# Slots for the extra VectorE work, and per-group waits of the K squares, in a distance-attention kernel

## What was changed

Two things. The K and Q squares of both engines wait for the evacuations of the two groups that they read (2i+2 of the pair's 24) instead of all 12 (GpSimd) or of nothing but the row sums (ScalarE). And the rule that set the slots of the groups from a first slot is replaced by tables: of first slots, of evacuations, of V's turns and placements, and of the two parts of `hi_lo`, which stood in one slot (81). The slots of K and Q stay as they were. Groups of G move by at most one slot; those of V start at 76, 85, 88, 95, 98, 106, 109, 116 (before: 75, 85, 90, 95, 100, 105, 110, 115), and V's banks from the second group on are swapped.

```diff
--- before.py
+++ after.py
@@ -207,19 +207,18 @@
             return "G", gi - 12
         return "V", gi - 16
 
-    def first_slot(gi):
-        if gi < 12:
-            return 4 * gi
-        if gi < 16:
-            return 51 + 6 * (gi - 12)
-        return 75 if gi == 16 else 85 + 5 * (gi - 17)
+    FIRST = [4 * i for i in range(12)] + [51, 58, 64, 70] + [76, 85, 88, 95, 98, 106, 109, 116]
+    EVAC = [4 * i + 4 for i in range(12)] + [55, 61, 67, 73] + [79, 88, 91, 98, 101, 109, 112, 119]
+    TURN = [82, 91, 94, 101, 104, 112, 115, 122]
+    PLACE = [83, 92, 95, 103, 105, 113, 116, 123]
+    HILO = [81, 82]
 
     def bank_of(gi):
         if gi < 12:
             return gi % 2
-        return 1 if gi < 17 else gi % 2
-
-    START = {first_slot(gi): gi for gi in range(GPP)}
+        return 1 if gi < 16 else (gi + 1) % 2
+
+    START = {FIRST[gi]: gi for gi in range(GPP)}
 
     def sync_prog(sync):
         sync.dma_start(out=cst[:], in_=cst_h).then_inc(s_cst, 16)
@@ -352,8 +351,6 @@
                 tensor.wait_ge(s_wvg, 16 * (q + 1))
                 tensor.wait_ge(s_ppf, done + gi)
             elif gi == 17:
-                tensor.wait_ge(s_v, 8 * (q - 1) + 1)
-            elif gi == 18:
                 tensor.wait_ge(s_hl, 2 * q + 2)
             else:
                 tensor.wait_ge(s_v, 8 * (q - 1) + gi - 17)
@@ -381,8 +378,8 @@
                     tensor.wait_ge(s_ppf, GPP * (q - 1) + 11)
                 tensor.wait_ge(s_ksq, 12 + 6 * (q - 1) + m // 2 + 1)
                 rowsum(ppb[0], m, m)
-            gi = START.get(j - 6)
-            if gi is not None and gi >= 16:
+            if j in TURN:
+                gi = 16 + TURN.index(j)
                 tensor.wait_ge(s_ppf, GPP * (q - 1) + gi + 1)
                 turn_v(ppb[bank_of(gi)])
 
@@ -488,16 +485,18 @@
                 out=Vs[q % 2][:, n * 768:(n + 1) * 768].rearrange("p (t k e) -> p t k e", k=3, e=64)[:, :, 0:3:2, :],
                 in_=src.bitcast(BF16)[:, 0:512].rearrange("p (t k e) -> p t k e", k=2, e=64)).then_inc(s_v, 1)
 
-        def hi_lo(q, src):
-            vector.wait_ge(s_ksum, 12 * (q + 1))
-            if q >= 1:
-                vector.wait_ge(s_kq[0], 96 * q)
-                vector.wait_ge(s_kq[1], 96 * q)
-            vector.tensor_scalar(out=hl[:, 0:512], in0=src[0:24, :], scalar1=cst[0:24, 3:4], scalar2=None,
-                                 op0=ALU.mult).then_inc(s_hl, 1)
-            vector.wait_ge(s_hl, 2 * q + 1)
-            vector.scalar_tensor_tensor(out=hl[:, 512:1024], in0=src[0:24, :], scalar=cst[0:24, 3:4],
-                                        in1=hl[:, 0:512], op0=ALU.mult, op1=ALU.subtract).then_inc(s_hl, 1)
+        def hi_lo(q, src, part):
+            if part == 0:
+                vector.wait_ge(s_ksum, 12 * (q + 1))
+                if q >= 1:
+                    vector.wait_ge(s_kq[0], 96 * q)
+                    vector.wait_ge(s_kq[1], 96 * q)
+                vector.tensor_scalar(out=hl[:, 0:512], in0=src[0:24, :], scalar1=cst[0:24, 3:4], scalar2=None,
+                                     op0=ALU.mult).then_inc(s_hl, 1)
+            else:
+                vector.wait_ge(s_hl, 2 * q + 1)
+                vector.scalar_tensor_tensor(out=hl[:, 512:1024], in0=src[0:24, :], scalar=cst[0:24, 3:4],
+                                            in1=hl[:, 0:512], op0=ALU.mult, op1=ALU.subtract).then_inc(s_hl, 1)
 
         for i in range(2):
             vector.memset(Vs[i][:].rearrange("p (t c) -> p t c", c=192)[:, :, 64:128], 1.0).then_inc(s_ms, 1)
@@ -517,7 +516,8 @@
                 vector.wait_ge(s_cst, 64)
                 vector.tensor_scalar(out=bq2[:], in0=bias[:, 1:2], scalar1=-2.0, scalar2=None,
                                      op0=ALU.mult).then_inc(s_bq, 1)
-        hi_lo(0, pA[0])
+        hi_lo(0, pA[0], 0)
+        hi_lo(0, pA[0], 1)
 
         def second(u):
             vector.wait_ge(s_p1, u + 1)
@@ -526,24 +526,21 @@
                                         in1=pS[u % 2][:], op0=ALU.add, op1=ALU.mult).then_inc(s_p2, 1)
 
         def splice(q, j):
-            gi = START.get(j - 4)
-            if gi is not None and gi < 12:
+            if j in EVAC:
+                gi = EVAC.index(j)
                 if gi == 0:
                     vector.wait_ge(s_kq[0], 96 * q)
                     vector.wait_ge(s_kq[1], 96 * q)
-                evac(q, gi, ppb[bank_of(gi)])
-            gi = START.get(j - 3)
-            if gi is not None and gi >= 12:
                 if gi > 16:
                     vector.wait_ge(s_vt, 8 * q + gi - 16)
                 evac(q, gi, ppb[bank_of(gi)])
-            gi = START.get(j - 7)
-            if gi is not None and gi >= 16:
-                if gi == 16:
+            if j in PLACE:
+                n = PLACE.index(j)
+                if n == 0:
                     vector.wait_ge(s_av, UPP * (q - 1))
-                place_v(q, gi - 16, ppb[bank_of(gi)])
-            if j == 81:
-                hi_lo(q, ppb[0])
+                place_v(q, n, ppb[bank_of(16 + n)])
+            if j in HILO:
+                hi_lo(q, ppb[0], HILO.index(j))
 
         def normalise(n, step):
             h, qc = n // 4, n % 4
@@ -661,6 +658,7 @@
                               func=AF.Abs_reciprocal_sqrt).then_inc(s_p1, 1)
 
         def k_square(q, i):
+            scalar.wait_ge(s_ppf, GPP * (q - 1) + 2 * i + 2)
             scalar.wait_ge(s_ksum, 12 * q + 2 * i)
             scalar.activation(out=sq[:], in_=st[:, i * 1024:(i + 1) * 1024], func=AF.Square).then_inc(s_ksq, 1)
 
@@ -724,7 +722,7 @@
         gpsimd.dma_start(out=Wvg[:], in_=wvg_h[1]).then_inc(s_wvg, 16)
 
         def k_square(q, i):
-            gpsimd.wait_ge(s_ppf, GPP * (q - 1) + 12)
+            gpsimd.wait_ge(s_ppf, GPP * (q - 1) + 2 * i + 2)
             if i == 0:
                 gpsimd.wait_ge(s_kq[0], 96 * q)
                 gpsimd.wait_ge(s_kq[1], 96 * q)
```

## The computation

```python
def attn(X, W_in, b_in, W_out, b_out):            # 16 heads, Q, K, V, G of 64 each
    P = (X @ W_in + b_in).reshape(b, t, 16, 256).transpose(2, 0, 1, 3)
    Q, K, V, G = split(P, 4, axis=-1)
    d2 = sum(Q*Q)[..., :, None] + sum(K*K)[..., None, :] - 2 * Q @ K.T
    W = (1e-4 + sqrt(max(d2, 0))) ** -2
    W = W / (1e-4 + W.sum(-1, keepdims=True))
    return heads_joined(G * (W @ V)) @ W_out + b_out
x = X + attn(layernorm(X), ...)                   # X is 4 x 4096 x 1024
y = x + layernorm(x) @ sign(W_ffn).T
```

## The kernel as it stood

| | |
|---|---|
| time, median of 3 runs | 2349.02 us (2341.62 to 2376.63) |
| the profiled execution | 2345.01 us |
| its span, slowest core (7) | 2343.3 us |
| spans of the 8 cores | 2330.9 to 2343.3 us |
| mean granted TensorE clock, core 7 | 0.873 of full speed |
| busy: TensorE, VectorE, ScalarE, GpSimd | 1852.1, 1681.1, 2068.4, 2006.7 us |

### One profiled run, no edit

One profiled execution on the slowest core, in us unless ns is written; L12 is line 12 of the kernel. 1 busy time (PEld: TensorE's weight loads), 2 busy tenths in 40 slices (PEclk: granted clock), 3 DMA queues, 4 the chain that ended last, 5 costly groups with the idle time before them and its releaser, 6 DMA issues.

```text
span 2343.3 us, 28569 instructions; the slowest of 8 cores (2330.9 to 2343.3 us)
## 1 busy us (share of the span) xinstructions
PE 1852.1 (79%) x6976; PEld 629.0 (27%) x6976; DVE 1681.1 (72%) x1703; ACT 2068.4 (88%) x2270; POOL 2006.7 (86%) x1094
## 2 busy tenths in 40 slices
PE   4867878777777878777777778777787788999898
PEld 2322222222222222222222222222222222222244
DVE  8657677767776777767776777767776777676666
ACT  3578999989998999989998999989998999999711
POOL 0178999989998999989998999989998999999840
PEclk9979988999899987999899988999999986555699
DMA  6410101010010101010000101010000005000212
GB/s 180 136 38 1 23 1 24 1 23 1 1 23 1 23 1 23 1 23 1 5 20 1 23 1 24 1 23 1 15 10 1 14 1 149 37 1 1 90 64 81
DMA packets 16013, 63.63 MB, mean 27 GB/s; under 512 B 2800, under 2 KB 3184, under 8 KB 14576
## 3 DMA queue, kind: packets, MB, share of 16 engines
q1 hardware_dynamic: 13408, 51.33, 7.5%
q0 software_dynamic: 2448, 10.49, 2.7%
HBM read 50.93 MB, written 8.39 MB: 25 GB/s over the span
## 4 chain that ended last, share of the span: by engine, by line
ACT 39%; issue 28%; PE 23%; DVE 7%; POOL 1%; ACTq 1%; DMA 1%; DVEq 0%; SPq 0%; POOLq 0%
ACT yr L660 20%; ACT yr L670 17%; PE pS L334 6%; DVE yr L525 4%; PE pA L405 4%; PE pp L276 4%; PE pS L427 2%; PE pp L450 2%; PE pp L286 2%; ACT sE L680 1%; POOL wr L739 1%; POOL sq L733 1%; ACTq L655 1%; DVE bns L510 0%; ACT sq L665 0%
## 5 line engine op out<-in xcount | busy, mean ns | idle before, releaser
L739 POOL TENSOR_TENSOR wr<-yr 128x1024 bf16<-128x1024 f32 x1024 | 1907.2, 1890 | 80.4 <-ACT yr L670 74.7
L525 DVE SCALAR_TENSOR_TENSOR yr<-yr,pS 128x1024 f32<-128x1024 f32 x1024 | 1249.4, 1221 | 577.7 <-ACT yr L660 571.0
L660 ACT ACTIVATE yr<-pS 128x1024 f32<-128x1024 f32 x1024 | 1067.2, 1042 | 97.6 <-PE pS L334 94.4
L670 ACT ACTIVATE yr<-yr 128x1024 f32<-128x1024 f32 x1024 | 1104.7, 1079 | 7.1 <-DVE yr L525 5.8
L334 PE MATMUL pS<-Qh,Kh 68*128 68x512 bf16 x2048 | 711.5, 433 | 399.5 <-DVE yr L525 382.7
L405 PE MATMUL pA<-wr,Vs 128*128 128x512 bf16 x2048 | 712.5, 434 | 1.1 <-POOL wr L739 1.1
L334 PEld LDWEIGHTS pS<-Qh,Kh 68*128 68x128 bf16 x2048 | 153.2, 101 | 912.7 <-issue 889.7
L405 PEld LDWEIGHTS pA<-wr,Vs 128*128 128x128 bf16 x2048 | 211.8, 108 | 361.4 <-issue 202.5
L276 PE MATMUL pp<-XnT,Wkq 128*128 128x512 bf16 x768 | 239.5, 403 | 2.9 <-ACT XnT L644 2.9
L276 PE MATMUL pp<-XnT,Wvg 128*128 128x512 bf16 x768 | 235.1, 417 | 0.8 <-ACT Vs L629 0.8
L286 PE MATMUL pp<-sq,esum 128*24 128x512 f32 x168 | 97.2, 663 | 41.6 <-POOL sq L733 41.6
(11 more groups left out here) (55 smaller groups left out, 677.1 us busy)
## 6 DMA issues: line engine op xcount, KB each, us to landing
xst<-x SPq DMA_DIRECT2D x32, 512.0 KB, 4.3
Kh<-st SPq DMA_DIRECT2D x16, 512.0 KB
xt<-x SPq DMA_DIRECT2D x16, 512.0 KB, 11.7
y<-xt SPq DMA_DIRECT2D x16, 512.0 KB, 2.6
Wkq<-w_kq POOLq DMA_DIRECT2D x8, 512.0 KB, 5.2
Wvg<-w_vg POOLq DMA_DIRECT2D x8, 512.0 KB, 5.2
Qh<-st SPq DMA_DIRECT2D x16, 256.0 KB
wffn<-w_ffn SPq DMA_DIRECT2D x1, 4096.0 KB, 24.9
```

The lines of the kernel that those rows point to most:

```text
L525: vector.scalar_tensor_tensor(out=yr[:, o:o + 1024], in0=yr[:, o:o + 1024], scalar=0.5 / EPS, in1=pS[u % 2][:], op0=ALU.add, op1=ALU.mult) ...
L660: scalar.activation(out=yr[:, o:o + 1024], in_=pS[u % 2][:], func=AF.Abs_reciprocal_sqrt).then_inc(s_p1, 1)
L670: scalar.activation(out=yr[:, o:o + 1024], in_=yr[:, o:o + 1024], func=AF.Abs_reciprocal_sqrt, bias=EPS * EPS, scale=2.0 * EPS).then_inc(s ...
L739: gpsimd.tensor_tensor(out=wr[u % (2 * YB)][:], in0=yr[:, o:o + 1024], in1=yr[:, o:o + 1024], op=ALU.mult).then_inc(s_sq, 1)
```

## Expected

ScalarE was taken as the limit over most units, GpSimd close behind, both stopping at the first K square. 2349 less 50 for the stop, less 10 for shared slots, plus 5 for V's bursts: 2294 us, range 2266 to 2322.

## Timing with the edit

Run time went down by 3.5%.

The changed kernel takes 2264.42 us (median of 4 runs, 2261.36 to 2295.41); the kernel before took 2345.32 us beside it (2340.86 to 2376.63). The ratio is 0.9654, 95% interval 0.9627 to 0.968: about 81 us, 3.5%, faster. The profiled execution took 2263.88 us.

What follows compares the result with a forecast made beforehand.

Steps and rivals of the forecast that it cites:

- The main cause: At a pair's first K square, GpSimd's wait for the twelfth evacuation leaves ScalarE dry: seven times 7.18, 50 us gained.
- the term of the table: Slots no longer shared and the double hi_lo split: 10 us gained, against 5 us lost for V's groups in twos.
- "ScalarE absorbs most" of a shared slot: Where a normalising step met an evacuation or placement, scores came late but cost only 0.25 us each, 42 in all: 10 us.
- V's groups in twos load TensorE in longer bursts: In V's slots, groups standing back to back load TensorE in longer bursts: 5 us lost.
- The counter-argument of the forecast: In G's and V's slots, half of the 50 us is given back as waits: 2319 us; within 2% had chance 0.35.

## Afterwards

### Why the prediction had the way right and the size too small

The forecast was 2294 us, 2266 to 2322: 2349 us less 50 for a stop that the new waits remove and less 5 net for the table of slots. Measured were 2264.42 us, a little below that range, against 2345.32 before. The times of slots below are distances between the starts of ScalarE's first pass in successive units (a unit, one 128x1024 piece of the weights, fills one slot; ScalarE passes over it twice), for one pair of heads, as the mean of the cores and of the seven pairs that carry projections.

**The main cause was named rightly: the removed stop is 56 of the 80 us that these seven pairs gain.** Before, GpSimd came to the first K square of a pair at slot 44 and waited for the twelfth evacuation, 59.7 us in seven waits; TensorE waited for the square before its row sums, 41.6 us; the scores stand behind the sums, and ScalarE ran dry. That the stop lies on the path is shown by the run in which the new waits alone were put into the kernel before: it took 2286.42 us, a ratio of 0.975, and ScalarE's wait for scores fell from 94.4 to 39.6 us.

**Its size was a little short.** The prediction took ScalarE's idle time in one pair, 7.18 us, times seven. By the starts of ScalarE's units the stop cost 7.90 us a pair, 55 us. The idle time ends with the first unit after the stop, but the next is still late: TensorE's granted clock had fallen to 0.53 while it waited, and the first row sum took 1.87 us instead of 1.04.

**The step that failed is the term of the table**, which the prediction put at 10 us gained, for slots no longer shared, less 5 lost, for V's groups in twos. Behind the new waits the table gained 24 us (the seven pairs take 1770.4 us with the waits alone, 1746.3 with the whole change). Of the 30 us between the forecast and the measured time, 19 are this term's and 5 the stop's; 4 lie in the kernel before, which took 2345.32 us beside the change and not 2349. Two readings were wrong in the term. The runs that put each back lost 17 and 16 us; a part of that is counted in both, so the two are not to be added.

- *"ScalarE absorbs most" of a shared slot.* It doesn't. ScalarE starts a unit every 1.85 us with almost nothing idle between, and a score that comes late is not made up for: from slot 0 on no slot takes less than that on the mean. With the shared slots alone put back into the changed kernel (five normalising steps beside an evacuation or placement, and both parts of hi_lo), the seven pairs took 17 us longer: 0.41 us for each of the 42, not 0.25. The slot that the prediction read, the one of G's first evacuation, is among the cheaper ones: it cost 0.2 us (2.07 against 1.85), and its late scores took 0.59 us at full clock. Where V's last evacuation shared a slot, 118, the late scores took 1.01 us, and the distance from one first pass to the next grew from 1.94 to 2.60 us in the first pair; the waits of ScalarE understate it and show 0.35 and 0.16 us. How much of the higher price is the clock's was not tried. On the slowest core ScalarE's waits for scores and for VectorE fall from 45.3 us with the new waits alone to 27.2 with the table, 18 of the 24 us; the rest I put down to passes of ScalarE that no longer overlap, which was not measured by itself.
- *V's groups in twos load TensorE in longer bursts: 5 us lost.* The sign was wrong. With V's groups one by one again, and no slot shared, the seven pairs took 16 us longer. In slots without a projection TensorE has little more than the unit's four multiplies, and its granted clock can fall to half, 1.2 of 2.4 GHz: in slot 90, behind two such slots, it was 0.50 to 0.62 in 17 of 28 cases (seven pairs on four cores) and 1.00 in the others, 0.71 by time. The next group then starts at half clock, where a slot with three projection multiplies does not fit in 1.85 us: in one such slot the scores took 1.06 us and the three multiplies 1.28, against 0.59 and 0.81 at full clock. Groups in twos leave three pauses between slots 85 and 116 in place of six, if longer ones; the slots of the starts behind them were granted 0.80 to 0.93, against 0.57 to 0.71 in five of the six starts of single groups. That it is the clock and not the placing of the slots is shown by adding work: two multiplies of no use in each of seven empty slots brought the granted clock of slots 89 and 90 from 0.82 and 0.71 to 1.00, slots 87 to 92 from 11.66 to 11.11 us a pair, the seven pairs from 1762.3 to 1745.4 us (1746.3 in the changed kernel), and the whole kernel, in one run, from 2284.47 to 2260.28 us.

The evidence for the second point was in the trace before. In these two windows of the first spliced pair (core 7; busy us and number of instructions of TensorE, its weight load, VectorE, ScalarE, GpSimd; granted clock; DMA share and GB/s) G's slots have the full clock and a full ScalarE, and the last of V's 0.77 of the clock and a ScalarE that is idle for 2.5 of 45 us:

```profile
255.00:285.00 30.00, 25.01 (x93) 7.22 (x90) 22.45 (x22) 29.95 (x33) 30.00 (x17) 1.00 0.13 27
...
345.00:390.00 45.00, 35.92 (x128) 12.45 (x128) 33.82 (x35) 42.50 (x46) 41.33 (x23) 0.77 0.07 16
```

The prediction does not use the clock.

The page "TensorE: Matmul & The Clock Gate" of the Trainium skill, section "What's actually happening", says that the default state is throttled "and activity releases the throttle". The trace agrees: in two windows of the same slots the granted clock was 0.54 behind light slots and 1.00 behind filled ones.

**The counter-argument of the forecast**, that half of the stop would be lost again in the slots of G and V, held for a small part: slots 51 to 74, G's, took 0.83 us a pair longer, 6 us in all. With the new waits alone they took only 0.1 us longer and with the table alone 0.3, so neither costs it by itself. With both, the granted clock of slots 57 to 62 is 0.94, against 1.00 with the waits alone and 0.98 with the table alone; that this is the reason was not tried.

**What stays open.** The waits alone gain 56 us in the seven pairs and the table alone 33 (1793.1 against 1826.0 us), together 80, which is 9 less than the sum. The 9 are spread over the slots of the first row sums, of G and of V; the granted clock of some of these is higher with the table alone (0.95 to 0.99 in slots 120 to 122, 0.64 to 0.71 with the whole change), but a cause was not isolated.

### What to carry to other kernels

Where several engines run a pipeline two buffers deep, read what an engine's lateness costs from the distance between the starts of the bounding engine's instructions, not from its idle time: the idle rows left out a quarter of what the table was worth. Order the extra work of each engine so that no slot carries two pieces, and let a wait ask for exactly what is read. Before calling a dense stretch of TensorE work a risk, look at the granted clock of the light stretch ahead of it; two groups together can be cheaper than two groups apart.

### What the chip showed that I had not expected

TensorE got faster when it was given more to do. With V's groups one by one, two multiplies of no use in each of seven empty slots made the kernel 24 us faster (2260.28 against 2284.47 us, the first in one run; 17 us of it show in the slots of the seven pairs). And the clock was low without long idle gaps: the last pair has no projections, and these are 100 us of it in the changed kernel (core 3; columns as in the two windows of before above),

```profile
1950.00:2050.00 100.00, 96.85 (x209) 22.58 (x208) 69.58 (x62) 99.80 (x109) 96.92 (x53) 0.50 0.00 1
```

TensorE is granted half clock throughout and counts as busy for 96.85 of 100 us; its longest gap there is 0.75 us, and ScalarE is nevertheless full. The section "HAM oscillation — how this bites in real kernels" of the Trainium skill's page "TensorE: Matmul & The Clock Gate" tells of falls after gaps in TensorE's work; here the clock stayed low without such gaps, and the measurement decides.
